# Constant products on an otherwise waiting TensorE, and a normalisation split over two engines, in a four-layer kernel

### Which function is being tuned?

```python
def _layernorm(x, axis=-1, eps=1e-05):
    m = jnp.mean(x, axis=axis, keepdims=True)
    v = jnp.var(x, axis=axis, keepdims=True)
    return (x - m) / jnp.sqrt(v + eps)
...
x = L0_attn_x
for attn, ffn in layers:            # four pairs, each with its own formulas
    xn = _layernorm(x)
    x = x + attn(xn, ...) + ffn(xn, ...)
```

```python
logits = x @ router_w.T
top_vals, top_idx = jax.lax.top_k(logits, 2)
routing_weights = jax.nn.softmax(top_vals, axis=-1)
```

### What was edited?

A function `keep_warm` issues n products of a constant identity with a row of masks; its result goes to a bank of PSUM that nobody reads before it is written again. It is called in layer 0's last round (3 products of 128 columns after each of the nine products of steps 1 to 3) and at that layer's end (40 of 256 columns), in the routing part of layers 1 and 3 (16 of 256 columns ahead of it, 4 after each group), and in the thin rounds of layer 2 (4 of 128 columns in a step). Of every four chunks that are normalised for routing, ScalarE keeps two and VectorE takes two, four iterations behind its statistics; TensorE waits for both.

```diff
--- before.py
+++ after.py
@@ -475,6 +475,10 @@
                     else:
                         pe.wait_ge(err_ready, i + 1)
                         pe.matmul(bank_u[:, 0:D], xn[:, n % 3, j, :], err[:, j % 2, :], start=True, stop=True).then_inc(u_full, 1)
+                    if n == rounds - 1 and j >= 1:
+                        G.wait_taken(pe, ("rest", n))
+                        keep_warm(pe, g, G.b[G.at["rest", n] % G.n][:, 0:D], 3)
+            keep_warm(pe, g, G.b[G.at["rest", rounds - 1] % G.n][:, 0:S], 40)
 
         @block.gpsimd
         def _(pool):
@@ -756,6 +760,7 @@
     s.var_ready, n["var_ready"] = Signal(sem("var_ready")), groups
     s.shift_ready, n["shift_ready"] = Signal(sem("shift_ready")), groups
     s.xn_ready, n["xn_ready"] = Signal(sem("xn_ready")), groups
+    s.xn_rest, n["xn_rest"] = Signal(sem("xn_rest")), groups
     s.turned, n["turned"] = Signal(sem("turned")), groups + tiles
     s.xnT_ready, n["xnT_ready"] = Signal(sem("xnT_ready")), groups + tiles
     s.products, n["products"] = Signal(sem("products")), 3
@@ -771,6 +776,7 @@
         s.var_ready.base += n["var_ready"]
         s.shift_ready.base += n["shift_ready"]
         s.xn_ready.base += n["xn_ready"]
+        s.xn_rest.base += n["xn_rest"]
         s.turned.base += n["turned"]
         s.xnT_ready.base += n["xnT_ready"]
         s.products.base += n["products"]
@@ -832,12 +838,19 @@
     return q
 
 
-def rank_pe(pe, g, q, s, gate, turn_banks, logit_banks):
+def keep_warm(pe, g, out, n):
+
+    for _ in range(n):
+        pe.matmul(out, g.ident16[:, :], g.mask_row[:, 0:out.shape[-1]], start=True, stop=True, skip_group_check=True)
+
+
+def rank_pe(pe, g, q, s, gate, turn_banks, logit_banks, spare):
 
     SG = q.xn.shape[1] // 4
 
     def turn(j):
         s.xn_ready.wait(pe, j + 1)
+        s.xn_rest.wait(pe, j + 1)
         if j >= 2:
             s.xnT_ready.wait(pe, j - 1)
         b = turn_banks[j % 2]
@@ -855,11 +868,13 @@
         if half == SG // 2 - 1:
             last.then_inc(s.products.sem, 1)
 
+    keep_warm(pe, g, spare, 16)
     for j in range(SG + 1):
         if j < SG:
             turn(j)
         if j >= 1:
             logits(j - 1)
+        keep_warm(pe, g, spare, 4)
 
 
 def count_pe(pe, g, q, s, count_banks):
@@ -899,7 +914,7 @@
     for j in range(SG + 1):
         if j < SG:
             s.shift_ready.wait(act, j + 1)
-            for c in range(4 * j, 4 * j + 4):
+            for c in range(4 * j, 4 * j + 2):
                 last = act.activation(q.xn[:, c, :], g.x_all[:, c, :], ACT.Identity, bias=q.shift[:, c:c + 1],
                                       scale=q.rstd[:, c:c + 1])
             last.then_inc(s.xn_ready.sem, 1)
@@ -939,7 +954,7 @@
 def stats_dve(dve, g, q, s, ch):
     SG = q.xn.shape[1] // 4
     measured, joined = {}, {}
-    for j in range(SG + 2):
+    for j in range(SG + 4):
         if j < SG:
             for c in range(4 * j, 4 * j + 4):
                 measured[j] = ch.mark(dve.bn_stats(q.stats[:, c, :], g.x_all[:, c, :]))
@@ -947,10 +962,16 @@
             ch.wait(measured[j - 1])
             for c in range(4 * j - 4, 4 * j):
                 joined[j - 1] = ch.mark(dve.bn_aggr(q.mv[:, c, :], q.stats[:, c, :]))
-        if j >= 2:
+        if 2 <= j < SG + 2:
             cs = slice(4 * j - 8, 4 * j - 4)
             ch.wait(joined[j - 2])
             dve.tensor_scalar(q.var[:, cs], q.mv[:, cs, 1], LN_EPS, None, ALU.add).then_inc(s.var_ready.sem, 1)
+        if j >= 4:
+            s.shift_ready.wait(dve, j - 3)
+            for c in range(4 * j - 14, 4 * j - 12):
+                last = dve.tensor_scalar(q.xn[:, c, :], g.x_all[:, c, :], q.rstd[:, c:c + 1], q.shift[:, c:c + 1],
+                                         ALU.mult, ALU.add)
+            last.then_inc(s.xn_rest.sem, 1)
 
 
 def rank_dve(dve, g, q, s, ch, logit_banks, count_banks, scale):
@@ -1228,7 +1249,7 @@
                     last = pe.matmul(b[:, c * P:(c + 1) * P], oT[:, c * P:(c + 1) * P], w["out1"][:, :], start=True, stop=True)
                 C.filled(last, ("out", of))
 
-            rank_pe(pe, g, q, s, w["gate1"], turn_banks, logit_banks)
+            rank_pe(pe, g, q, s, w["gate1"], turn_banks, logit_banks, Xb[:, 0:S])
             pe.wait_ge(setup_done, 2)
             project(("q", 0, 0))
             project(("q", 0, 1))
@@ -1998,6 +2019,9 @@
                     turned(t)
                     for item in beside(rd, t):
                         do(item)
+                    if rd[0] in ("before", "after") or (rd[0] == "last" and 1 <= t < WPAIRS):
+                        A.wait_earlier(pe, rd)
+                        keep_warm(pe, g, g.bank[0][:, 0:P], 4)
 
             rounds(pe, one)
 
@@ -2529,7 +2553,7 @@
                                      start=(f == 0 and c == 0), stop=(f == FB - 1), skip_group_check=True)
                 last.then_inc(out_done, 1)
 
-            rank_pe(pe, g, q, s, w["gate3"], turn_banks, logit_banks)
+            rank_pe(pe, g, q, s, w["gate3"], turn_banks, logit_banks, g.bank[3][:, 0:S])
             project(0)
             project(1)
             count_pe(pe, g, q, s, turn_banks)
@@ -2857,6 +2881,7 @@
         g.ident, g.slots, g.iota, g.alibi = held["ident"], held["slots"], held["iota"], held["alibi"]
         g.neg_half = held["neg_half"]
         g.mask_causal, g.mask_anti = (masks16[:, i * WIDE:(i + 1) * WIDE].rearrange("p (m q) -> p m q", m=GH) for i in range(2))
+        g.mask_row = masks16[:, 0:WIDE]
         g.eyes = masks16[:, 2 * WIDE:2 * WIDE + 2 * SLOT].rearrange("p (j k) -> p j k", j=2)
         g.mask_local = masks16[:, 2 * WIDE + 2 * SLOT:MASKS].rearrange("p (y k) -> p y k", y=2)
         g.psum = ctx.enter_context(nc.psum_tensor("bank", [P, 8, 512], FP32))
```

### What does the profiler show before the change?

The page is one execution under the profiler, slowest core; times in us unless marked ns, Lnnn a source line. Parts: engine busy times, 40 slices in busy tenths (PEclk is TensorE's granted clock), DMA queues, the critical chain, the costliest instruction groups (busy, mean ns, idle before and its releaser), DMA issues. The chain is left out here.

```text
span 2866.1 us, 76487 instructions
## 1 busy us (share of the span) xinstructions
PE 2439.6 (85%) x30232; PEld 1824.1 (64%) x30232; DVE 2011.2 (70%) x5914; ACT 1680.5 (59%) x3663; POOL 790.0 (28%) x820
## 2 busy tenths in 40 slices
PE   7857899997889999999999999999996658999964
PEld 6744577775556666666656666666664537999943
DVE  5555544444577777877787777877774568999988
ACT  3333455554445555555655556555553568999997
POOL 3324300001232323223232333322231252111167
PEclk9959999998899999999999999999997678999997
DMA  6101255553000000000000000000000014666611
GB/s 209 38 14 32 71 154 154 154 160 110 11 15 4 17 17 17 10 9 17 17 17 2 17 17 17 15 4 13 13 13 6 7 42 146 197 195 205 194 41 51
DMA packets 104304, 175.16 MB, mean 61 GB/s; under 512 B 16272, under 2 KB 73744, under 8 KB 103824
## 3 DMA queue, kind: packets, MB, share of 16 engines
q1 hardware_dynamic: 94608, 153.20, 18.0%
q0 software_dynamic: 8192, 16.79, 2.0%
q10 hardware_dynamic: 1152, 0.27, 0.0%
HBM read 130.50 MB, written 26.74 MB: 55 GB/s over the span
## 5 line engine op out<-in xcount | busy, mean ns | idle before, releaser
L2015 POOL TENSOR_TENSOR l_rinv<-l_ssm,w_neg_half 128x8 f32<-128x8 f32 x128 | 210.2, 1642 | 564.6 <-DVE l_ssm L2312 564.5
L257 PE MATMUL bank<-l_kT,l_qT 32*128 32x128 f32 (+1 forms) x3072 | 359.4, 353 | 7.5 <-DVE l_qm L1382 6.0
L2046 ACT ACTIVATE l_probsT<-bank 128x768 f32<-128x768 f32 x256 | 207.9, 812 | 254.9 <-PE bank L257 252.1
L257 PE MATMUL bank<-l_qm,l_kT 32*128 32x128 f32 (+1 forms) x3072 | 355.3, 350 | 0.0
L276 DVE TENSOR_REDUCE l_tops<-bank 128x2 f32<-128x256 f32 (+1 forms) x384 | 196.1, 511 | 155.5 <-PE bank L257 147.0
L2724 DVE RECIPROCAL l_rden<-l_den 128x256 f32<-128x256 f32 x128 | 223.9, 1749 | 43.9 <-ACT l_den L2635 43.1
L893 POOL DMA_INDIRECT back<-sorted_y,pos x128 | 125.3, 979 | 379.4 <-DMA sorted_y<-l_y_tile 348.4
L277 DVE TENSOR_REDUCE l_tops<-bank 128x2 f32<-128x512 f32 (+1 forms) x384 | 227.8, 593 | 0.0
L257 PEld LDWEIGHTS bank<-l_kT,l_qT 32*128 32x128 f32 x3072 | 208.6, 192 | 15.7 <-DVE l_qm L1382 8.1
L2181 DVE TENSOR_REDUCE l_negmax<-bank 128x4 f32<-128x512 f32 x128 | 88.4, 691 | 170.6 <-PE bank L1778 170.2
L257 PEld LDWEIGHTS bank<-l_qm,l_kT 32*128 32x128 f32 x3072 | 206.0, 190 | 0.1
(11 more groups left out here) (354 smaller groups left out, 6839.9 us busy)
## 6 DMA issues: line engine op xcount, KB each, us to landing
l_expert<-in_experts SPq DMA_DIRECT2D x72, 768.0 KB, 4.1
l_expert<-in_experts SPq DMA_DIRECT2D x72, 578.0 KB, 3.5
l_x_tile<-sorted_x SPq DMA_DIRECT2D x144, 64.0 KB, 4.1
sorted_y<-l_y_tile SPq DMA_DIRECT2D x144, 64.0 KB, 3.7
l_v_half<-l_v SPq DMA_DIRECT2D x32, 264.0 KB, 3.2
sorted_x<-x_all SPq DMA_DIRECT2D x18, 256.0 KB
l_v_half<-l_v SPq DMA_DIRECT2D x32, 132.0 KB, 3.1
l_x<-in_x SPq DMA_DIRECT2D x8, 256.0 KB, 4.6
```

The costliest lines, as they stand in the source:

```text
L257: lasts.append(pe.matmul(bank[:, at:at + n * P], lhs[:, c * P:(c + 1) * P], rhs[:, x0 * P:(x0 + n) * P], start=False, stop=(i == 1), skip_ ...
L2015: pool.tensor_tensor(rinv[:, i, :], ssm[:, i, :], g.neg_half[:, 0:LH], ALU.pow).then_inc(rinv_ready[l], 1)
L2046: Bt.took(act.activation(probsT[:, (j // 2) % 2, 2 * (j % 2):2 * (j % 2) + 2, :], two[:, :, 0:AW], ACT.Exp), rd, use)
```

### How fast was the old version?

| | before |
|---|---|
| median of 3 | 2866.61 us (2864.22 to 2870.3) |
| profiled execution, its own time | 2867.87 us |
| its span | 2866.1 us |
| mean granted TensorE clock | 0.945 |
| TensorE busy | 2439.6 us (85%) |
| VectorE busy | 2011.2 us (70%) |
| ScalarE busy | 1680.5 us (59%) |
| GpSimd busy | 790.0 us (28%) |

### Faster or slower?

The edit hardly moved the run time (+0.45%).

The changed kernel takes 2882.53 us (median of 18 runs, 2869.42 to 2885.9) beside 2868.11 us of the kernel before on the same chips (18 runs, 2862.47 to 2878.07): ratio 1.0045, 95% interval 1.0035 to 1.0055. It is slower, by about 13 us; its profiled execution took 2880.05 us.

The account below looks back on a forecast made before the run. The prediction took short chains between engines, with TensorE at its lower clock, to bound the touched stretches. Gains of 5 + 3 + 1 + 5 = 14 us, less about 1 us for 40 products, gave 2854 us, range 2839 to 2872.

Parts of the forecast that it names:

- the clock rises in the routing loop: Routing parts of second and fourth layer: constants bring full clock, a group 0.75 us shorter; 3 us and 5 us gained.
- The sum at full clock: Routing loop: TensorE's own work about 1.25 us plus about 0.4 us of constants, so 1.7 us a group.
- the next bound: Routing loop: at full clock ScalarE, needing 1.64 + 0.60 = 2.24 us a group, would bind unless half its rows moved.
- The other side: Routing loops: clock stays at 0.50, 0.8 us more a group, 7 us a layer, about 2878 us; slower had chance 0.16.
- The 2 us that I took off the second layer: Second layer's routing part: VectorE still has setup fills after the statistics, so 3 us counted against the fourth layer's 5.
- forecast 0: First layer: 1 us gained in the last round by a higher clock, less about 1 us for 40 products at its end.
- forecast -5 us: Third layer's first and last rounds: clock 0.50 with TensorE busy 3.46 of 8 us; some 5 us should come back.

### Why was the prediction wrong?

The prediction was 2854 us, 14 us faster; the kernel became about 13 us slower (ratio 1.0045, interval 1.0035 to 1.0055), outside the range of 2839 to 2872 us.

**The main cause.** In the routing parts of the second and fourth layer, TensorE sets the pace at a granted clock of 0.50, which is 1.2 GHz. The change puts four constant products of 256 columns behind each group of four chunks, into a loop in which TensorE never waits. The clock stayed at 0.50 in both parts of the profiled execution, so the constants were pure extra work: they lengthened a group from 2.46 to 3.23 us, and the two routing parts by 4.8 and 5.1 us. These constants alone, added to the kernel before, made it slower by a ratio of 1.0040 (interval 1.0026 to 1.0054, some 11.5 us), and the two routing parts of its profiled execution were 11.1 us longer; with them left out of the changed kernel, what remained of the change had a ratio of 1.0003 (0.9994 to 1.0012).

**The step that failed: the clock rises in the routing loop.** The prediction's sum assumed that the constants bring the full clock there, and counted a gain of 5 us in the fourth layer and 3 us in the second for it. In the profile of the changed kernel the loop is at 0.50 in both layers. The row of before had said how hard it is: TensorE was busy for 8.00 of 8 us and was granted 0.50 all the same. So busy time as the profile counts it, in transposes and in products of only 8 columns with their weight loads, did not raise the clock, and adding 0.8 us of wide products to each 2.46 us was a bet without a row behind it. With twelve constants in place of four the clock went to 1.00 in both parts, in the one execution taken. Over all eight profiled executions, the six routing loops without constants stayed at 0.50, of the eight with four constants a group seven stayed at 0.50 and one rose, and both with twelve rose.

The page "TensorE: Matmul & The Clock Gate" of the Trainium skill says in its Part 1 that the slow clock is the default and that activity releases it. By that sentence alone one would expect an engine that is busy without a pause to be at the full clock. This case's trace agrees on the two levels (1.06 us and 0.60 us for the same four transposes, at 0.50 and at 1.00), and differs for this mix of work: 8.00 us busy in 8 us at 0.50. The measurement decides.

**The sum at full clock was about right, but the clock is not certain.** I had computed 1.7 us a group. With the split undone and all constants kept, the fourth layer's loop did reach 1.00 in the profiled execution. One group took 1.69 us while ScalarE had rows ready; then each took 2.02 us, with ScalarE doing all four chunks without a pause. So ScalarE would have been the next bound, as the prediction had it, but at 2.02 us and not at its 2.24 us, which added two rows that overlap. That routing part was 4.1 us shorter than before the change. No traced run shows four constants and the split together at full clock. In the same execution the second layer's loop stayed at 0.50 and lost 5.5 us. What decides between the two in the same code no run here shows.

**The other side was seen and was the right one.** The prediction's strongest counter-case was that the constants do not raise the clock, cost 0.8 us a group and 7 us in each of the two layers, and bring 2878 us. The measured cost is 0.77 us a group, and 5.5 and 5.6 us in the two layers with these constants alone. The 2878 us does not follow from its own terms: twice 7 us on 2866.6 us is 2881 us, or 2876 us with the gains elsewhere that it counted. The mechanism and the cost of a group stood in the text, but being slower by over 0.2% got a chance of only 0.16.

**The split over VectorE and ScalarE.** It was meant to matter once ScalarE was the bound. At half clock ScalarE was never the bound: after the change it waits 1.87 us in each group for TensorE. The split alone had a ratio of 0.9995 (0.9986 to 1.0004); its trace shows 0.6 us less in each routing part, because the first four chunks are ready 0.7 us sooner. The 2 us that I took off the second layer for VectorE's setup work were not lost at half clock: the two routing parts lengthened alike, by 4.8 and 5.1 us.

**The first layer: forecast 0 (1 us gained in the last round, 1 us spent on the 40 products at the layer's end), measured 1.9 us shorter in the profile; no effect of the constants is shown.** In this profile about 0.9 us goes with a clock that fell at 133.8 us and not at 131.7 us. But it fell within the same 3 us in all eight traces, at 131.9 to 134.3 us with these constants and at 131.7 to 134.1 us without. After the fall the steps took 3.58 us as before, with the constants in. Another 0.5 us was there before the first constant (at 132.70 us), and the last 0.5 us came behind the last step. Four more profiled executions with these constants reached the second layer's statistics at 150.30, 152.04, 152.01 and 151.94 us, three without them at 152.12, 152.17 and 152.96 us. The 40 products at the end, for which I had counted 1 us, cost nothing: they ended at 147.63 us, and the statistics began at 150.22 us.

**The third layer: forecast -5 us, measured +4.6 us.** This is the second failed step. I had priced what a higher clock gives in the rounds with few items, and put the constants themselves at nothing. Steps without work don't pace them, so in the first round 60 run in one stretch of 6.30 us ahead of the transposes, which were ready 2.6 us sooner. The first scores come after 24.08 to 24.85 us in the four traces with these constants, after 20.98 to 21.18 us in the four without: 3.4 us lost. In the last rounds the clock did rise, from a mean of 0.71 to 0.82 between the last two batches, and that stretch took 57.73 us in place of 59.24. But at the layer's end another 60 constants run 2.0 us past VectorE's last work and hold back the start of the fourth layer, so the last rounds as a whole lost 0.4 us. The remaining 0.7 us lies in the full rounds between, which took 1462 to 1470 us in the eight traces, whatever the kernel. With these constants left out of the changed kernel the ratio was 1.0034 (1.0021 to 1.0047) and the median 2885.79 us, so the traces show this part and the timing does not.

### What carries over to other kernels?

Constant products for the clock belong where TensorE waits, and must end before the next real product is ready. Even there they have to earn something: in this kernel all the constants outside the routing loops, with the split, came to a ratio of 1.0003. In a loop that TensorE paces at half clock they are paid in full until the clock rises, and it may rise in one execution of the loop and not in the next. Ask first what the loop costs if the clock stays low; here that was 0.77 us a group, against a gain of 0.44 us in the one loop where the clock rose. And check that such constants are paced by something in rounds of few items: products that wait for nothing run together, in front of the first real work and past the end of the block.

### What did the runs show of the hardware?

- A granted clock of 0.50 for over 20 us in which TensorE was busy without a gap: transposes of 128 columns and products of 8 columns, with four constants of 256 columns a group (3.23 us) or none (2.46 us). All six loops without constants that were traced stayed at 0.50.
- Twelve such constants a group raised it to 1.00 in both layers of the one execution taken. That loop took 2.56 us a group, 0.1 us more than the one at half clock without constants.
- One and the same loop with four constants, twice in one execution: 3.23 us a group at 0.50 in the second layer and 2.02 us at 1.00 in the fourth. It is the one rise among eight such loops traced.
- In the last rounds of the third layer, four constants of 128 columns a step raised the mean clock between the last two batches from 0.71 (all four traces without them) to 0.77 to 0.85 (all four with them).
